# A two-layer graph network on one core: edge loads, the flag, the first one-hots and the last output chunk are re-ordered

## The diff under test

The four loads of the edge lists (97 full rows and one short row, for `dst` and for `src`) are issued before the first load of x, which waits on ScalarE's queue for them; their padding is set by VectorE and is smaller. VectorE works on `dst` as soon as it is there, then on W0's range, then on `src`. The projected tiles of the node stage use five PSUM banks instead of six, and the sixth holds the flag, which is computed after the ninth node tile. The first four one-hot tiles are built before the last three `g_low`, ahead of the branch. The last output chunk runs tile by tile (all four k for one node tile) instead of k by k, each node tile is added when it is done, and its store is split in two.

```diff
--- before.py
+++ after.py
@@ -63,7 +63,9 @@
     X_TILE = 17
     PAD_X = 336
     PIECES = [(0, 10), (13, X_TILE), (X_TILE + 3, FULL), (10, 12), (FULL, NT), (12, 13), (X_TILE, X_TILE + 3)]
-    AHEAD = 6
+    AHEAD = 5
+    FLAG_BANK = 5
+    FLAG_AFTER = 8
     PER_LEAD = 2
     GA = NT - PER_LEAD * LEAD
     HALF_T = TILES // 2
@@ -258,7 +260,7 @@
             return ap.rearrange("p (a b) -> p a b", a=2)
 
 
-        pads_set, edges_in, pool_ready = sem("pads_set"), sem("edges_in"), sem("pool_ready")
+        pads_set, dst_in, src_in, edges_sent, pool_ready = (sem(n) for n in ("pads_set", "dst_in", "src_in", "edges_sent", "pool_ready"))
         x_in = [sem(f"x_in{g}") for g in range(5)]
         consts_in, eps_in = sem("consts_in"), sem("eps_in")
         dve_step = sem("dve_step")
@@ -304,6 +306,7 @@
         act_used = {l: sem(f"act_used{l}") for l in (2, 3, 4)}
         prod = {l: sem(f"prod{l}") for l in (2, 3, 4)}
         x1_in = [sem("x1_in0"), sem("x1_in1")]
+        end_done = sem("end_done")
         o_done, o_sent = sem("o_done"), [sem("o_sent0"), sem("o_sent1")]
 
         waits_apart = sem("waits_apart")
@@ -338,12 +341,11 @@
         @block.sync
         def _(sp):
 
-            for row, arr in ((DST, dst), (SRC, src)):
-                sp.dma_start(edges_i(row)[0:96, :], arr[0:96 * ROW].rearrange("(p e) -> p e", e=ROW)).then_inc(edges_in, 16)
             sp.wait_ge(pads_set, 2)
-            for row, arr in ((DST, dst), (SRC, src)):
-                sp.dma_start(edges_i(row)[96:EFULL, :], arr[96 * ROW:EFULL * ROW].rearrange("(p e) -> p e", e=ROW)).then_inc(edges_in, 16)
-                sp.dma_start(edges_i(row)[EFULL:EP, 0:ELEFT], arr[EFULL * ROW:E].rearrange("(p e) -> p e", p=1)).then_inc(edges_in, 16)
+            for row, arr, arrived in ((DST, dst, dst_in), (SRC, src, src_in)):
+                sp.dma_start(edges_i(row)[0:EFULL, :], arr[0:EFULL * ROW].rearrange("(p e) -> p e", e=ROW)).then_inc(arrived, 16)
+                sp.dma_start(edges_i(row)[EFULL:EP, 0:ELEFT], arr[EFULL * ROW:E].rearrange("(p e) -> p e", p=1)).then_inc(arrived, 16)
+            sp.sem_inc(edges_sent, 1)
 
             sp.wait_ge(lohi_ready, 2)
             sp.dma_start(base_dram[0, 0:TILES].rearrange("(p j) -> p j", j=ET), lohi[:, 0, :]).then_inc(lohi_out, 16)
@@ -444,19 +446,18 @@
             sp.dma_start(x1t[:, 0, 0:QT - 1, :], tiled["x1"][:, FULL - QT + 1:FULL, :]).then_inc(x1_in[0], 16)
             sp.dma_start(x1t[0:TW, 0, QT - 1, :], x1_dram[FULL * P:FULL * P + TW, :]).then_inc(x1_in[0], 16)
             out_store(DC // 2 - 1, 1)
+            sp.wait_ge(o_done, PAIR * (DC // 2 + 1) + 2)
+            sp.dma_start(tiled["out"][:, FULL - QT + 1:FULL - QT + 3, :], ot[:, 0, 0:2, :]).then_inc(o_sent[0], 16)
             sp.wait_ge(o_done, PAIR * (DC // 2 + 1) + QT - 1)
-            sp.dma_start(tiled["out"][:, FULL - QT + 1:FULL, :], ot[:, 0, 0:QT - 1, :]).then_inc(o_sent[0], 16)
+            sp.dma_start(tiled["out"][:, FULL - QT + 3:FULL, :], ot[:, 0, 2:QT - 1, :]).then_inc(o_sent[0], 16)
             sp.wait_ge(o_done, PAIR * (DC // 2 + 1) + QT)
             sp.dma_start(out[FULL * P:N, :], ot[0:REST, 0, QT - 1, :]).then_inc(o_sent[0], 16)
-            sp.wait_ge(o_sent[0], 16 * (DC // 2 + 3))
+            sp.wait_ge(o_sent[0], 16 * (DC // 2 + 4))
             sp.wait_ge(o_sent[1], 16 * (DC // 2 + 1))
 
 
         @block.gpsimd
         def _(pool):
-            pool.memset(edges_i(DST)[96:EP, :], N - 1).then_inc(pads_set, 1)
-            pool.memset(edges_i(SRC)[96:EP, :], P * NT).then_inc(pads_set, 1)
-            pool.wait_ge(pads_set, 2)
             pool.memset(xs[:, FULL, :], 0.0).then_inc(pool_ready, 1)
             pool.memset(ident[:, :], 0.0).then_inc(pool_ready, 1)
             pool.memset(zero16[:, :], 0.0).then_inc(pool_ready, 1)
@@ -571,6 +572,7 @@
         def _(act):
 
             act.dma_start(w0[:, :, :], W0.rearrange("(k p) n -> p k n", p=P)).then_inc(w0_in, 16)
+            act.wait_ge(edges_sent, 1)
             for g, (a, b) in enumerate(xgroups[:4]):
                 act.dma_start(xs[:, a:b, :], tiled["x"][:, a:b, :]).then_inc(x_in[g], 16)
             act.wait_ge(pool_ready, 1)
@@ -805,19 +807,22 @@
                 dve.wait_ge(dve_step, steps[0])
 
 
-            dve.wait_ge(w0_in, 16)
-            mark(dve.tensor_reduce(w0_abs[:, 0:1], w0[:, :, :], AX.XY, ALU.max))
-            mark(dve.tensor_reduce(w0_abs[:, 1:2], w0[:, :, :], AX.XY, ALU.min))
-            sync()
-            dve.scalar_tensor_tensor(w0_abs[:, 2:3], w0_abs[:, 1:2], -1.0, w0_abs[:, 0:1], op0=ALU.mult, op1=ALU.max).then_inc(abs_ready, 1)
-
-            dve.wait_ge(edges_in, 16 * 6)
+            dve.memset(edges_i(DST)[96:EP, ELEFT:ROW], N - 1).then_inc(pads_set, 1)
+            dve.memset(edges_i(SRC)[96:EP, ELEFT:ROW], P * NT).then_inc(pads_set, 1)
+
+            dve.wait_ge(dst_in, 32)
             done(dve.tensor_copy(edges(DF), edges_i(DST)))
             by_tile = edges(DF).rearrange("p (j e) -> p j e", e=P)
             dve.tensor_reduce(lohi[:, 0, :], by_tile, AX.X, ALU.min).then_inc(lohi_ready, 1)
             dve.tensor_reduce(lohi[:, 1, :], by_tile, AX.X, ALU.max).then_inc(lohi_ready, 1)
             dve.wait_ge(lohi_ready, 1)
             dve.tensor_scalar(tail[96:EP, :], lohi[96:EP, 0, ET - 1:ET], float(WIN), None, ALU.add).then_inc(tail_ready, 1)
+            dve.wait_ge(w0_in, 16)
+            mark(dve.tensor_reduce(w0_abs[:, 0:1], w0[:, :, :], AX.XY, ALU.max))
+            mark(dve.tensor_reduce(w0_abs[:, 1:2], w0[:, :, :], AX.XY, ALU.min))
+            sync()
+            dve.scalar_tensor_tensor(w0_abs[:, 2:3], w0_abs[:, 1:2], -1.0, w0_abs[:, 0:1], op0=ALU.mult, op1=ALU.max).then_inc(abs_ready, 1)
+            dve.wait_ge(src_in, 32)
             mark(dve.tensor_scalar(edges_i(AI), edges_i(SRC), 7, None, ALU.arith_shift_right))
             mark(dve.tensor_scalar(edges_i(BI), edges_i(SRC), P - 1, None, ALU.bitwise_and))
             sync()
@@ -882,12 +887,11 @@
                 g_low(t)
             ln_stats(4)
             ln_stats(5)
-            for t in range(6, GA):
+            for t in range(6, FLAG_AFTER + 1):
                 g_low(t)
             dve.wait_ge(flag_done, 1)
-            dve.tensor_copy(flag_i[:, :], ps[GA % AHEAD][0:1, 0:1]).then_inc(tables_ready, 1)
+            dve.tensor_copy(flag_i[:, :], ps[FLAG_BANK][0:1, 0:1]).then_inc(tables_ready, 1)
             dve.wait_ge(tables_ready, 1)
-
 
             def residual(n, b, p=P):
 
@@ -904,20 +908,6 @@
                 dve.wait_ge(hi0, n + 1)
                 dve.tensor_tensor(last_hl(n, p)[:, D:2 * D], h_buf0[0:p, :], last_hl(n, p)[:, 0:D], ALU.subtract).then_inc(lo0, 1)
 
-
-            slow = dve.value_load(flag_i[0:1, 0:1])
-
-            dve.sem_inc(u_out[1], 2)
-            dve.sem_inc(x1_done, 1)
-            dve.sem_inc(lo0, 1)
-
-            def u_half(f, c):
-                dve.wait_ge(lin[1], K1 * (c + 1))
-                dve.wait_ge(agg[1], 2 * c + f + 1)
-                dve.tensor_scalar(u_hi[:, f, :], ps[6 + f][:, 0:DW], UNSPLIT, None, ALU.mult).then_inc(u_hi_ready, 1)
-                dve.wait_ge(u_hi_ready, 2 * c + f + 1)
-                dve.scalar_tensor_tensor(u_lo[:, f, :], ps[6 + f][:, 0:DW], UNSPLIT, u_hi[:, f, :],
-                                         op0=ALU.mult, op1=ALU.subtract).then_inc(u_out[1], 1)
 
             def one_hots(i, half, before, used, ready, carry):
 
@@ -930,6 +920,26 @@
                                       t_carry[:, bass.ds(i * RING + t0, 4)].unsqueeze(2).to_broadcast([P, 4, NT]), ALU.is_equal)
                 for t in range(t0, t0 + 4):
                     dve.tensor_scalar(oh_key[:, t, :], iota_key[:, :], t_key[:, bass.ds(i * RING + t, 1)], None, ALU.is_equal).then_inc(ready, 1)
+
+            for t in range(FLAG_AFTER + 1, GA - 3):
+                g_low(t)
+            one_hots(0, 0, 0, counts_done, onehots, True)
+            for t in range(GA - 3, GA):
+                g_low(t)
+
+            slow = dve.value_load(flag_i[0:1, 0:1])
+
+            dve.sem_inc(u_out[1], 2)
+            dve.sem_inc(x1_done, 1)
+            dve.sem_inc(lo0, 1)
+
+            def u_half(f, c):
+                dve.wait_ge(lin[1], K1 * (c + 1))
+                dve.wait_ge(agg[1], 2 * c + f + 1)
+                dve.tensor_scalar(u_hi[:, f, :], ps[6 + f][:, 0:DW], UNSPLIT, None, ALU.mult).then_inc(u_hi_ready, 1)
+                dve.wait_ge(u_hi_ready, 2 * c + f + 1)
+                dve.scalar_tensor_tensor(u_lo[:, f, :], ps[6 + f][:, 0:DW], UNSPLIT, u_hi[:, f, :],
+                                         op0=ALU.mult, op1=ALU.subtract).then_inc(u_out[1], 1)
 
             with dve.If(slow > 0):
                 for t in range(GA, NT):
@@ -959,8 +969,8 @@
                         low(2 * m + b)
             with dve.Else():
                 dve.sem_inc(tables_free, 1)
-                dve.tensor_scalar(oh_b[:, 0, :], iota_b[:, :], t_b[:, TILES - 2:TILES - 1], None, ALU.is_equal)
```

(48 more changed lines are left out.)

## The program it belongs to

```python
h = relu(layernorm(x))                                   # 3125 x 256
x = x + relu((segment_sum(h[src], dst) + h) @ W0)        # layer 0
h = relu(layernorm(x))
h = (1 + eps) * h + segment_sum(h[src], dst)             # layer 1
for W, b, g, beta in ((W1,b1,g1,be1), (W2,b2,g2,be2), (W3,b3,g3,be3)):   # 256-512-1024-512
    z = h @ W + b
    h = elu(g * (z - mean(z, 0)) * rsqrt(var(z, 0) + 1e-5) + beta)
return x + (h @ W4 + b4)                                 # 512 -> 256
```

## Where the time went without the edit

| what | value |
|---|---|
| median of 3 runs | 809.16 us (807.82 to 810.34) |
| the profiled execution | 809.0 us, its span 807.2 us |
| mean granted TensorE clock | 0.99 |
| busy: PE / DVE / ACT / POOL | 752.8 / 496.9 / 439.9 / 166.6 us |
| chain that ended last | PE 71%, DVE 10%, issue 7%, POOL 3%, ACT 3%, DMA 2% |
| x loads (4 of 768 KB), issue to landing | 9.1 us, median |
| W0 load (256 KB), issue to landing | 3.5 us |
| loads of 384 KB late in the kernel, issue to landing | 3.4 us, median |
| W0's two reductions on DVE | 4.23 to 5.51 us |
| DVE on dst: cast, lowest, highest, tail | 7.54 to 9.46 us |
| DVE on src: four operations | 9.49 to 11.05 us |
| first x statistics on DVE | from 11.75 us |

### One profiled run, no edit

How to read it: one execution, slowest core, us unless ns; L and a number is a source line. 1 busy time by engine, 2 the same in 40 slices (tenths; PEclk the granted TensorE clock), 3 DMA queues, 4 the chain that set the end, 5 groups by cost and what they waited for, 6 DMA issues and landing times.

```text
span 807.2 us, 16882 instructions
## 1 busy us (share of the span) xinstructions
PE 752.8 (93%) x4834; PEld 599.5 (74%) x4834; DVE 496.9 (62%) x1306; ACT 439.9 (55%) x879; POOL 166.6 (21%) x289
## 2 busy tenths in 40 slices
PE   3977999899899998999999979999999999999797
PEld 2744877677677874666556659999999999999685
DVE  6688999899799321211122155655577777777684
ACT  3878889788688420111001145555565866665792
POOL 5500144334244221000006032500017000000400
PEclk9999999999999999999999989999999999999999
DMA  7000011111111422000020020000000100000053
GB/s 203 8 16 1 22 42 41 41 46 53 40 39 40 134 72 83 1 1 1 0 104 0 0 104 1 0 0 0 0 1 1 46 1 0 26 1 2 0 159 114
DMA packets 33109, 29.12 MB, mean 36 GB/s; under 512 B 8377, under 2 KB 31066, under 8 KB 33052
## 3 DMA queue, kind: packets, MB, share of 16 engines
q1 hardware_dynamic: 27766, 23.16, 9.3%
q10 hardware_dynamic: 5286, 5.30, 2.0%
HBM read 18.95 MB, written 9.49 MB: 35 GB/s over the span
## 4 chain that ended last, share of the span: by engine, by line
PE 71%; DVE 10%; issue 7%; POOL 3%; ACT 3%; DMA 2%; ACTq 1%; DVEq 1%; SPq 0%; POOLq 0%
PE ps L1381 33%; PE ps L1189 15%; PE ps L1431 5%; PE ps L1195 5%; PE ps L1336 4%; DVE oh_key L932 4%; PE ps L1162 3%; PE ps L1284 3%; DVE oh_b L926 1%; POOL ln_tmp L513 1%; DVE oh_carry L929 1%; PE ps L1218 1%; ACT counts L662 1%; DMA feat_dram<-hl 1%; DVE ln_st L898 1%
## 5 line engine op out<-in xcount | busy, mean ns | idle before, releaser
L1381 PE MATMUL ps<-act_hi,weights_in_counts 128*128 128x448 f32 x672 | 210.1, 367 | 6.0 <-issue 6.0
L662 ACT ACTIVATE counts<-ps 128x350 f32 x392 | 163.6, 492 | 26.8 <-PE ps L1287 10.2
L1195 PE MATMUL ps<-feat,counts 128*128 128x256 f16 (+1 forms) x1250 | 164.4, 273 | 1.8 <-DVE feat L848 0.9
L1381 PEld LDWEIGHTS ps<-act_hi,weights_in_counts 128*128 128x128 f32 x672 | 127.1, 189 | 16.5 <-issue 6.3
L1189 PE MATMUL ps<-counts,feat 128*128 (+1 forms) x700 | 134.8, 353 | 2.1 <-DMA feat<-feat_dram 1.1
L1195 PEld LDWEIGHTS ps<-feat,counts 128*128 (+2 forms) x1250 | 110.3, 98 | 22.1 <-issue 2.7
L1189 PEld LDWEIGHTS ps<-counts,feat 128*128 128x128 f16 x700 | 67.6, 98 | 65.3 <-issue 2.4
L746 ACT ACTIVATE e_buf<-counts,bn_shift,bn_scale 128x448 f32 (+1 forms) x112 | 84.7, 757 | 55.2 <-DVE t_buf L1055 37.3
L1284 PE MATMUL ps<-oh_key,oh_b 128*128 128x350 f16 x392 | 95.4, 314 | 16.5 <-ACT counts L662 13.4
L932 DVE TENSOR_SCALAR oh_key<-iota_key,t_key 128x350 f16<-128x350 f16 x392 | 102.7, 327 | 0.0
L738 ACT ACTIVATE counts<-ps,bias 128x448 f32 x28 | 17.7, 634 | 154.6 <-PE ps L1336 154.6
(11 more groups left out here) (154 smaller groups left out, 933.2 us busy)
## 6 DMA issues: line engine op xcount, KB each, us to landing
weights_in_counts_<-in_L_gnn_W_dram SPq DMA_DIRECT2D x2, 2048.0 KB, 7.8
counts<-in_x_dram ACTq DMA_DIRECT2D x4, 768.0 KB, 9.1
xt<-in_x_dram SPq DMA_DIRECT2D x24, 128.0 KB
x_dram<-xt SPq DMA_DIRECT2D x24, 128.0 KB, 1.7
feat_dram<-hl SPq DMA_DIRECT2D x23, 128.0 KB, 1.9
last_rows<-x_dram SPq DMA_DIRECT2D x4, 384.0 KB, 3.4
last_rows<-x_dram SPq DMA_DIRECT2D x3, 512.0 KB, 4.6
out_dram<-last_rows SPq DMA_DIRECT2D x4, 384.0 KB
```

What stands on the lines that cost most here:

```text
L662: act.activation(counts[:, :, bass.ds(first, WIN)], ps[t % BANKS][:, 0:KEYS].rearrange("p (a w) -> p a w", w=WIN), ACT.Copy).then_inc(wind ...
L1195: pe.matmul(ps[6 + b][0:w, 0:D], flat_counts[:, bass.ds(s * AW + tile * P, w)], feat[:, s, part * D:(part + 1) * D], start=(s == 0 and par ...
L1381: ins = pe.matmul(ps[bank + m][:, 0:DW], wt[l][:, k, cols], a[:, slot, :], start=(start and n == 0), stop=(stop and n == 2))
```

## Timing with the edit

Change in run time: +1.4%.

The kernel with the change takes 820.5 us (820.13 to 821.35, 4 runs) against 809.01 us before (807.82 to 810.34, 4 runs): a ratio of 1.0141, 95% interval 1.0128 to 1.0153, or 11.5 us slower. The forecast was 805.3 us, with a range of 803.3 to 807.8. The span of the profiled execution grew from 807.2 to 818.5 us, with the mean granted clock unchanged (0.990 and 0.989) and PE busy for 752.4 us against 752.8. So TensorE's work did not grow: it starts later.

What follows compares the result with a forecast made beforehand. The prediction took TensorE to bound almost the whole span, its bulk unchanged; three terms where it stands still, -1.6 us at the start, -1.1 at the branch and -1.2 at the end, sum to -3.9 us: 805.3 us, range 803.3 to 807.8.

Steps and rivals of the forecast that it cites:

- The start term: Start of the kernel: dst, issued before x, lands at about 4.4 us; edge table's turn starts near 9.6; about -1.6 us.
- x issued later: Start: x issued about 1.5 us later could delay the first statistics and eat the start's gain and more: about 809.5 us.
- The branch term: At the branch: one-hots built ahead let TensorE count right after its node tile, branch 0.3 us later; net about -1.1 us.
- The end term: End: store of three tiles lands at 804.6 us, and a 0.37 us wait for a bank goes; about -1.2 us.

## Looking back

### Why the prediction was wrong

The prediction added three terms: -1.6 us at the start, -1.1 us at the branch, -1.2 us at the end, 805.3 us in all. The kernel took 820.5 us against 809.0, outside the range of 803.3 to 807.8 us.

**The main cause: each edge list's load of 97 rows runs on one DMA engine.** The change joined a load of 96 rows and one of a single row into one of 97. While it ran, the trace shows 25 GB/s and a DMA share of 0.07, a sixteenth, for 7.5 us on end. VectorE got dst at 11.97 us instead of 7.54 and src at 23.01, and the first turn of a node tile moved from 16.7 to 30.2 us. With the loads parted into 96 and one row again and all else of the change kept, the kernel took 806.7 us (ratio to before 0.997, 0.996 to 0.998). With the 97-row loads alone in the old kernel it took 831.1 us. With 94 and three rows it took 813.5 us. These three row counts agree with a rule by which a load takes the largest number of engines up to 16 that divides its rows: 16 for 96, two for 94, one for 97. In the microsecond before the first packets of x the DMA share was 0.16 with 94 rows (two of sixteen engines are 0.125), where it was 0.07 with 97. The Trainium skill, page "DMA: Bandwidth & Descriptors", section "Why a DMA increments its semaphore by 16 and not by 1", states that rule: "picks the largest k ≤ 16 that divides both of those dim sizes", meaning the slowest dimension of each side. The traces agree with it at all three row counts, and at a fourth: while the last store, of 53 rows, moves its packets, the share is 0.07 too, before and after. The largest power of two that divides the rows, up to 16, would give the same numbers for 96, 94, 97 and 53; no run here tells that rule from this one. Not all of the 13.5 us is the one engine alone: by an estimate, a second load of 194 KB behind dst needs 7.8 us at 25 GB/s and would be in at about 19.8 us (11.97 + 7.8). It came at 23.01, with x moving beside it from 10.83 us on; that this made up the other 3 us or so is argued, not isolated.

**The start term, "issued before x, dst should land at about 4.4 us".** This is the step that failed: dst was taken up at 11.97 us. I took the landing time from W0's load (3.5 us), which has 128 rows, and asked only what the loads had to share the engines with, not how many engines they would use. The diff showed the 96 become 97. Where the landing is as assumed, the rest of the step holds: with 96 rows dst was cast at 4.82 us, src followed with no wait, and the turn of the edge table came at 9.90 us, forecast near 9.6 (its own terms, 4.4 and 5.0 us of VectorE's work, add up to 9.4). That is -1.3 us against the forecast -1.6.

**x issued later.** The prediction named this as the strongest way to a slower kernel, with 809.5 us. It did not cost: with the loads of 96 rows, x was issued at 3.35 us instead of 1.23, and its statistics began at 10.46 us with no wait. With x not held back the first turn of a node tile came 1.9 us later (17.3 against 15.4 us), and the times did not differ clear of noise (807.9 and 806.7 us). In the change itself x started at 10.83 us, because the issue of the last small src load took 7.51 us behind the 97-row loads; the statistics at 25.28 us still followed src, so it was the arrival of src that set the start.

**The branch term, -1.1 us.** This was wrong too. The prediction took the one-hots (the tiles that VectorE builds for the counting) as what TensorE waited for at 42.99 us, before its first counting matmul, and left out the idle time right behind that matmul, 0.89 us, marked "issue". With the one-hots ahead that idle time grew to 2.2 to 2.5 us and took the gain. From the end of the node stage's last projection to the second counting matmul it is 5.5 us before (38.74 to 44.20), 5.4 after (52.55 to 57.93), 5.65 with 96 rows and 5.8 with 96 rows and the one-hots behind the branch. Over all eight traces it is 5.2 to 5.8 us with the one-hots behind the branch and 5.4 to 5.7 with them ahead. The two kernels with 96 rows took 806.7 and 805.7 us, one-hots ahead and behind, ratios whose intervals overlap. So of the 1.1 us at most 0.1 to 0.2 is to be seen in these traces, within their own spread, and nothing in the times. What fills the idle time was not tested. The Trainium skill, page "Runtime: NRT & Kernel Launch", section "Instruction fetch mechanics", says that a taken branch to code outside the fetched window stalls until the code is loaded; idle time marked "issue" behind this branch would fit it, but no run here isolates it.

**The end term, -1.2 us.** The direction was right and the size too small: 2.1 us. From VectorE's last step of the last activation to the end of the span it was 13.5 us before (793.69 to 807.2) and 11.4 after (807.13 to 818.5). Half is the work: the small store is issued 7.0 us after the start of that activation instead of 8.1, where the prediction counted 0.37 us for a bank. The other half is the landing: 4.3 us from that issue to the end instead of 5.4, forecast as 0.9 us. That forecast had the large store land last, at 804.6 us, and the small one alone 1.9 us after its issue, for which it named no row. The trace of before shows otherwise: from 804.6 to 806.4 us only a sixteenth of the engines is busy, at 24 GB/s, which is the small store of 53 rows. It lands last in both kernels, and even alone it took 4.3 us. The question that the start term missed stood here too, and no run split this store. With the new end alone in the old kernel the time was 807.9 us (ratio 0.9982, 0.997 to 0.9994).

**The sum.** Start +13.5 us, branch about 0, end -2.1 us give 11.4 us against 11.3 in the spans and 11.5 in the times. With loads of 96 rows the same sum would be -1.3 and -2.1, 3.4 us; 2.4 us were measured in the times (1.6 to 3.2 by the interval). What the last microsecond is stays open: single profiles of these kernels differ by about 1 us in the middle, where nothing was changed.

### What to carry to other kernels

Before you join or cut a load, look at its row count and its largest divisor up to 16: two loads of 97 rows cost 13.5 us of start, the same rows as 96 and one cost nothing, and fewer DMAs were the slower ones. A DMA share of a sixteenth in the stretch where an engine waits for a load tells you to look for this, and the last store of this kernel, 53 rows, still shows it. And before you count on the end of a wait, look at the idle time right behind it: where it is marked "issue", what you take away from the wait may come back there.

### What the runs showed of the hardware

- With packets of 2 KB, the load of 97 rows moved 25 GB/s at a DMA share of a sixteenth (91 packets in 7.5 us); with packets of 1 KB, the store of 53 rows moved 18 and 24 GB/s at the same share. Where x was issued alongside from the start, the last edge load landed at 30.56 us; where x was held until 10.83 us, at 23.01 us.
- The issue of a DMA is not always short: a 1.3 KB load behind two of 97 rows held its queue for 7.51 us in the change, and 11.84 us where only the 97-row loads were put into the old kernel. The same issue took 0.25 to 0.42 us behind loads of 94 or 96 rows. In the change x, which waited for that issue, was issued at 10.83 us instead of 1.23.
- After the branch TensorE did one counting matmul and then stood for 0.5 to 2.5 us; the second started 5.2 to 5.8 us after the last projection of the node stage in all eight kernels, with the one-hots ahead of the branch or behind it.
